# Early swaps sent position by position, and Pool's rotations held until the next position's gated part

## The chip, the cores and the metric

The kernel runs on 1 core of one Trainium2 chip. The metric is the device time of one execution in microseconds (us), smaller is better. The kernel before took 1418.38 us, the median of 3 runs (1417.85 to 1419.2).

## What is computed

The input x is 8 sequences of 256 tokens with 512 features. Three residual blocks follow one another, all in float32:

```python
x = x + 0.5 * ffn(layernorm(x))
x = x + attention(layernorm(x))
x = x + 0.5 * ffn(layernorm(x))
```

`ffn` is a dense 512 x 512 product plus low-rank experts: 28 experts of rank 8, of which each token takes its best two by the logits `xf @ gate_W.T`, weighted by a softmax over the two and by 2. `attention` has 32 query heads and 8 key and value heads of width 128, a causal mask and rotary position embedding on q and k; its weights are 4-bit codes (0 to 15, minus 8) with one scale per 128 input rows and output column. In the rotary step even and odd features of a head form pairs that are rotated by an angle of the position:

```python
re = xe * cos - xo * sin
ro = xo * cos + xe * sin
```

## The kernel before

**Stages.** The 2048 tokens are 16 tiles of 128, or 8 pairs (`PAIRS`). The first ffn runs over positions p = 0 to 7, one pair each (`ffn_position(0, p)` on TensorE L414, ScalarE L615, VectorE L874). Then the attention runs in 32 items (`ITEMS`), each one sequence under one key head with its four query heads. The second ffn again has 8 positions.

**One position of the first ffn.** TensorE forms logits and the low-rank product in one PSUM bank (`gate_lora`), then the 24 matmuls of the dense part; near their end it waits on `hg_done` and transposes the gated low-rank part `hg` (L437). VectorE meanwhile updates x with the result of the position ahead (L887), takes its statistics (L779), and runs two interleaved chains of small operations: `gate_steps` (the two best experts and their weights) and `root_steps` (the inverse root of the variance). The first chain ends with L859, which writes `hg` (it lies in vT) and raises `hg_done`; at position p its value becomes p + 1. After that VectorE splits results into high and low parts (L813), which read PSUM.

**Units.** The heads of q, k and v are made by units of 128 features over a duo of sequences (512 tokens): four products of converted codes and x, which TensorE runs as L482 and L483; ScalarE takes the first (L674) and VectorE adds the other three (L927, `chunks`). Five units run inside the first ffn, at the end of its positions 3 to 6:

```python
EARLY = {3: [K], 4: [Q, Q + 1], 5: [Q + 2], 6: [Q + 3]}
FIRST = [V, UNITS + K, UNITS + Q]
```

The three of `FIRST` follow behind position 7. The scores (L508) of item 0 wait for `rope_done` of 5 rotations.

**Rotation.** Even and odd features of a head are stored as two halves of 64 partitions. `swap_halves(r)` (L334) on SyncE's queue waits until the unit is complete (`ev_done`) and, as there are two swap buffers, until rotation r - 2 is done (`rope_done`); then it sends two DMAs that copy the halves crosswise into `swap`. `rotate(r)` (L1059) on Pool waits for them and issues three instructions of 128 x 512 (L1066, L1067, L1070), the last raising `rope_done`.

**Weight pieces.** `piece` (L314) on SyncE loads one piece of codes into one of 3 buffers `raw`, after the piece three places ahead in the list has been used. The order is six q pieces, then o pieces. The q pieces are converted by ScalarE at the end of positions 0 to 5 (L657). The first three o pieces are multiplied with their scales by VectorE at the end of position 6 (L938, `dequant`); later ScalarE splits them and Pool makes the low parts `w_lo` (`ready_lo`, L1077).

**Order of the queues.** Each engine runs its list in program order. SyncE before: all six q pieces, the o pieces 0 to 2, all swaps of the early units and of `FIRST`, the fourth o piece, and then the items' swaps and pieces. Pool before: it waits once for the constants, and then rotates in the order of the swaps.

Of the kernel before, what the change touches and what calls it, by code (L numbers as in the profile page):

```python
# [39 lines left out]
K, Q, V = 0, 1, 5  # L40
UNITS = 6
ROPED = 5
# [12 lines left out]
def units_of(i):  # L55

    j = i // 2 + 1
    if i % 2 == 0:
        n = [UNITS * j + Q + 1, UNITS * j + Q + 2, UNITS * j + Q + 3]
    else:  # L60
        n = [UNITS * j + V, UNITS * (j + 1) + K, UNITS * (j + 1) + Q]
    return [x if x < UNITS * JOBS else None for x in n]
# [3 lines left out]
EARLY = {3: [K], 4: [Q, Q + 1], 5: [Q + 2], 6: [Q + 3]}  # L66
FIRST = [V, UNITS + K, UNITS + Q]
FIRST_UNITS = [n for p in sorted(EARLY) for n in EARLY[p]] + FIRST
# [39 lines left out]
def ready_in(i):  # L108
    g, k = divmod(i, PER)
    if g + 1 < NKV:  # L110
        return [(kind, g + 1, x) for kind, x in READY.get(k, [])]
    return [("f", 0, f) for f in LAST_READY.get(k, [])]
# [7 lines left out]
RAWS, SCLS, SWAPS = 3, 4, 2  # L120


def build(nc, x_in, qkv_codes, o_codes, o_scales, qkv_scales, f_weights, cos_q, sin_q, cos_k, sin_k,
          mask_in, ident_in, iota_in, out):
    with ExitStack() as ctx:
# [3 lines left out]
        def sem(name):  # L129
            return ctx.enter_context(nc.semaphore(name))  # L130
# [84 lines left out]
        ge_done, hg_done, ht_done, hth_done, htl_done = (sem(n) for n in ("ge_done", "hg_done", "ht_done", "hth_done", "htl_done"))  # L215
# [34 lines left out]
        def f32(ap):  # L250
            return ap.bitcast(F32)

        def raw_slot(r):

            return r % RAWS, 16 * (r // RAWS + 1)

        def scl_slot(m):
            return m % SCLS, 16 * (m // SCLS + 1)
# [34 lines left out]
            at = ((j // DUOS) * UNITS + u) * DC + c  # L293
            return qks[:, at:at + 1]

        def roped_of(i):

            return [ROPED * (n // UNITS) + n % UNITS for n in units_of(i) if n is not None and n % UNITS != V]

        FIRST_ROPED = [ROPED * (n // UNITS) + n % UNITS for n in FIRST_UNITS if n % UNITS != V]  # L300

        block = ctx.enter_context(nc.Block())

# [1 line left out]
        def _(sp):  # L305
# [8 lines left out]
            def piece(kind, g, k):  # L314
                r = PIECE[kind, g, k]
                slot, _ = raw_slot(r)
                if r >= RAWS:
                    before = PIECES[r - RAWS]
                    m = OF_KIND[before] + 1
                    sp.wait_ge({"q": conv_done, "o": deq_done, "f": fl_done}[before[0]], m)  # L320
                if kind == "q":
                    sp.dma_start(raw[:, slot, :], qkv_codes[g * UNITS + k]).then_inc(raw_in[slot], 16)
                elif kind == "f":
                    sp.dma_start(raw[:, slot, :].bitcast(F32), f_weights[k]).then_inc(raw_in[slot], 16)
                else:
                    sp.dma_start(raw[:, slot, :], o_codes[g * REP + k]).then_inc(raw_in[slot], 16)
                    m = OF_KIND[kind, g, k]
                    if m >= SCLS:
                        sp.wait_ge(ow_done, m - SCLS + 1)
                    to, _ = scl_slot(m)  # L330
                    sp.dma_start(scl[:, to, :], o_scales[g * REP + k:g * REP + k + 1, :].to_broadcast([P, W]))\
                      .then_inc(scl_in[to], 16)

            def swap_halves(r):  # L334

                j, u = divmod(r, ROPED)
                n = UNITS * j + u
                slot, half = r % SWAPS, HD // 2
                sp.wait_ge(ev_done, 3 * n + 3)
                if r >= SWAPS:  # L340
                    sp.wait_ge(rope_done, r - SWAPS + 1)
                src = features(n)
                sp.dma_start(swap[0:half, slot, :], src[half:HD]).then_inc(swap_in[slot], 16)
                sp.dma_start(swap[half:HD, slot, :], src[0:half]).then_inc(swap_in[slot], 16)
# [11 lines left out]
                 (mask[:], mask_in), (qks[:], qkv_scales))  # L356
            for u in range(UNITS):
                piece("q", 0, u)
            for h in range(RAWS):
                piece("o", 0, h)  # L360
            for r in FIRST_ROPED:
                swap_halves(r)
            for h in range(RAWS, REP):
                piece("o", 0, h)
            for i in range(ITEMS):
                for r in roped_of(i):
                    swap_halves(r)
                if i + 1 < ITEMS:
                    for kind, g, k in ready_in(i + 1):
                        piece(kind, g, k)  # L370
# [686 lines left out]
        @block.gpsimd  # L1057
        def _(pool):
            def rotate(r):  # L1059
                j, u = divmod(r, ROPED)  # L1060
                q = features(UNITS * j + u).rearrange("p (b t) -> p b t", b=2)
                slot = r % SWAPS
                o = swap[:, slot, :].rearrange("p (b t) -> p b t", b=2)
                cos, sin = (cosk, sink) if u == K else (cosq, sinq)
                pool.wait_ge(swap_in[slot], 32 * (r // SWAPS + 1))
                pool.tensor_tensor(q, q, cos[:, :].unsqueeze(1).to_broadcast([P, 2, S]), ALU.mult).then_inc(cosm_done, 1)  # L1066
                pool.tensor_tensor(o, o, sin[:, :].unsqueeze(1).to_broadcast([P, 2, S]), ALU.mult).then_inc(sinm_done, 1)  # L1067
                pool.wait_ge(cosm_done, r + 1)
                pool.wait_ge(sinm_done, r + 1)
                pool.tensor_tensor(q, q, o, ALU.add).then_inc(rope_done, 1)  # L1070

            def ready_lo(kind, g, k):
                m = OF_KIND[kind, g, k]
                if kind == "o":
                    pool.wait_ge(owh_done, m + 1)
                    at = (g & 1) * GO + k * D
                    pool.tensor_tensor(w_lo[:, at:at + D], scl[:, scl_slot(m)[0], :], f32(w_hi[:, at:at + D]), ALU.subtract)\  # L1077
                        .then_inc(ow_done, 1)
                elif kind == "f":
                    pool.wait_ge(fh_done, m + 1)  # L1080
                    to = slice(k * W, (k + 1) * W)
                    pool.tensor_tensor(f_lo[1][:, to], f32(raw[:, raw_slot(PIECE[kind, g, k])[0], :]), f32(f_hi[1][:, to]),
                                       ALU.subtract).then_inc(fl_done, 1)

            pool.wait_ge(const_in, 16 * NDMA_CONST)
            for r in FIRST_ROPED:
                rotate(r)
            for h in range(RAWS):
                ready_lo("o", 0, h)
            for i in range(ITEMS):  # L1090
                if i == 0:
                    for h in range(RAWS, REP):
                        ready_lo("o", 0, h)
                for r in roped_of(i):
                    rotate(r)
                for kind, g, k in ready_in(i):
                    ready_lo(kind, g, k)
# [55 lines left out]
```

## Time and profile before

| what | value |
|---|---|
| median of 3 runs | 1418.38 us (1417.85 to 1419.2) |
| profiled execution | 1420.14 us, of which the span is 1418.3 us |
| mean granted TensorE clock | 0.992 of full speed |
| TensorE matmuls busy | 1362.8 us (96%) |
| VectorE busy | 1135.0 us (80%) |
| ScalarE busy | 876.3 us (62%) |
| Pool busy | 663.4 us (47%) |

The span is the time from the first to the last instruction of one profiled execution. A time such as 120.72 us counts from its start. The first ffn ends near 160 us, the items take the time to about 1300 us, the second ffn the rest. In a row of the order of time stand the start, the duration, the engine, the line of the code, the operation, what is written and read, shapes and count, and in brackets the idle time of the engine just before with what ended it. Busy shares are means over stages with different limits. A granted clock of 1.00 is TensorE's upper level, 2.4 GHz, and 0.5 its lower one, 1.2 GHz; a value between is a mix of both.

### The profile page before, as it was taken

The page shows a single profiled execution, that of the slowest core. Times are in us where ns is not written, and L with a number is a line of the kernel's source. Part 1 is how long each engine was busy: PE and PEld are TensorE (multiplying, and loading weights), DVE is VectorE, ACT ScalarE, POOL GpSimd, SP SyncE. Part 2 cuts the span into 40 slices and gives each one's busy share as a digit, 9 for nine tenths or more (in the row PEclk, how much of TensorE's full clock was granted, in tenths as well). Part 3 has the DMA queues.
Part 4 walks back from the last instruction along what each step waited for, and adds up shares of the span by engine and source line. Part 5 has one row for each costly group of instructions (what it writes and reads, how often), then busy time and mean ns, then how long its engine had stood idle before and what let it go on. Part 6 is the DMA issues. An engine that isn't in the chain of part 4 may idle for free.

```text
span 1418.3 us, 20529 instructions
## 1 busy us (share of the span) xinstructions
PE 1362.8 (96%) x6784; PEld 1101.6 (78%) x6784; DVE 1135.0 (80%) x2038; ACT 876.3 (62%) x2336; POOL 663.4 (47%) x524
## 2 busy tenths in 40 slices
PE   6987799999999999999999999999999999998998
PEld 5776577787778778787878777778887888877887
DVE  6677788888888888888888888888888888886664
ACT  5644466666666666666676666666766666666451
POOL 0004266555655565546555655565556555660000
PEclk9999999999999999999999999999999999999999
DMA  6001122222222222222222222222222222220011
GB/s 229 15 31 45 37 52 66 74 58 52 67 75 61 53 68 75 60 53 67 75 60 53 67 75 60 52 64 75 58 51 68 75 60 52 68 52 1 31 45 46
DMA packets 49577, 85.99 MB, mean 61 GB/s; under 512 B 7616, under 2 KB 8512, under 8 KB 49472
## 3 DMA queue, kind: packets, MB, share of 16 engines
q1 hardware_dynamic: 49472, 84.68, 22.0%
q8 instruction: 55, 0.90, 0.3%
q14 instruction: 50, 0.41, 0.1%
HBM read 38.52 MB, written 4.19 MB: 30 GB/s over the span
## 4 chain that ended last, share of the span: by engine, by line
PE 87%; DVE 8%; ACT 3%; issue 1%; DMA 0%; SPq 0%; DVEq 0%; ACTq 0%
PE ps L382 15%; PE ps L384 14%; PE ps L383 14%; PE ps L482 12%; PE ps L508 12%; PE ps L483 11%; PE ps L522 4%; DVE qT L927 2%; PE ps L515 2%; ACT qT L674 2%; PE ps L491 1%; DVE bn L779 1%; PE ps L388 1%; PE ps L437 1%; DVE x L887 1%
## 5 line engine op out<-in xcount | busy, mean ns | idle before, releaser
L482 PE MATMUL ps<-xT_hi,codes 128*128 128x512 f32 x768 | 329.0, 428 | 11.0 <-DVE vT L927 3.1
L927 DVE SCALAR_TENSOR_TENSOR qT<-ps,qks,qT 128x512 f32<-128x512 f32 x384 | 287.6, 749 | 56.1 <-ACT qT L674 28.5
L483 PE MATMUL ps<-xT_lo,codes 128*128 128x512 f32 x768 | 303.3, 395 | 0.0
L681 ACT ACTIVATE probs<-ps,nmax 128x128 f32<-128x128 f32 (+1 forms) x512 | 207.9, 422 | 113.0 <-DVE nmax L954 113.0
L1066 POOL TENSOR_TENSOR qT<-qT,cosq 128x512 f32<-128x512 f32 x128 | 165.6, 1294 | 233.6 <-DMA swap<-qT 233.4
L382 PE MATMUL ps<-w_hi,oT_hi 128*128 128x512 f32 (+1 forms) x544 | 228.8, 421 | 2.5 <-DVE oT_lo L813 2.5
L482 PEld LDWEIGHTS ps<-xT_hi,codes 128*128 128x128 f32 x768 | 144.7, 188 | 95.8 <-ACT qT L674 35.6
L597 ACT ACTIVATE oT_hi<-ps 128x512 fp32r<-128x512 f32 (+1 forms) x144 | 86.0, 597 | 209.9 <-PE ps L384 172.7
L384 PE MATMUL ps<-w_lo,oT_hi 128*128 128x512 f32 (+1 forms) x544 | 212.8, 391 | 0.0
L383 PE MATMUL ps<-w_hi,oT_lo 128*128 128x512 f32 (+1 forms) x544 | 212.4, 390 | 0.0
L1066 POOL TENSOR_TENSOR kT<-kT,cosk 128x512 f32<-128x512 f32 x32 | 41.4, 1295 | 354.6 <-DMA swap<-kT 354.6
L691 ACT ACTIVATE probs<-probs,rinv 128x128 f32<-128x128 f32 (+1 forms) x512 | 194.5, 463 | 9.3 <-DVE rinv L958 9.3
L508 PE MATMUL ps<-kT,qT 128*128 128x128 f32 (+1 forms) x1024 | 188.5, 327 | 0.0
L508 PEld LDWEIGHTS ps<-kT,qT 128*128 128x128 f32 x1024 | 164.4, 191 | 20.7
L1070 POOL TENSOR_TENSOR qT<-qT,swap 128x512 f32<-128x512 f32 x128 | 165.8, 1296 | 18.4
L813 DVE TENSOR_TENSOR oT_lo<-ps,oT_hi 128x512 fp32r<-128x512 f32 (+1 forms) x144 | 98.9, 687 | 92.0 <-ACT oT_hi L597 92.0
L1067 POOL TENSOR_TENSOR swap<-swap,sinq 128x512 f32<-128x512 f32 x128 | 165.1, 1290 | 0.0
L483 PEld LDWEIGHTS ps<-xT_lo,codes 128*128 128x128 f32 x768 | 145.8, 190 | 19.9
L813 DVE TENSOR_TENSOR pT_lo<-ps,pT_hi 128x512 fp32r<-128x512 f32 (+1 forms) x200 | 134.8, 705 | 8.0 <-ACT pT_hi L597 5.2
L597 ACT ACTIVATE pT_hi<-ps 128x512 fp32r<-128x512 f32 (+1 forms) x200 | 115.5, 611 | 18.9 <-PE ps L515 16.4
L954 DVE TENSOR_REDUCE nmax<-ps 128x4 f32<-128x512 f32 (+1 forms) x128 | 122.6, 958 | 4.4
L674 ACT ACTIVATE qT<-ps,qks 128x512 f32<-128x512 f32 x128 | 88.1, 689 | 58.7 <-PE ps L483 58.7
(97 smaller groups left out, 2438.6 us busy)
## 6 DMA issues: line engine op xcount, KB each, us to landing
swap<-qT SPq DMA_DIRECT2D x256, 128.0 KB, 2.3
raw<-qkv_codes SPq DMA_DIRECT2D x48, 256.0 KB, 2.9
raw<-o_codes SPq DMA_DIRECT2D x32, 256.0 KB, 2.9
scl<-o_scales SPq DMA_DIRECT2D x32, 256.0 KB, 3.3
swap<-kT SPq DMA_DIRECT2D x64, 128.0 KB, 2.3
out<-x SPq DMA_DIRECT2D x8, 512.0 KB, 2.8
x<-x_in SPq DMA_DIRECT2D x1, 2560.0 KB, 13.2
qT<-f_weights SPq DMA_DIRECT2D x8, 256.0 KB, 6.2
```

The source lines that it names most:

```text
L382: pe.matmul(to, a_hi, b_hi, start=first, stop=False, skip_group_check=True)
L383: pe.matmul(to, a_lo, b_hi, start=False, stop=False, skip_group_check=True)
L384: return pe.matmul(to, a_hi, b_lo, start=False, stop=last, skip_group_check=True)
L482: pe.matmul(to, codes[:, u, c, :], xT_hi[:, duo, c, :], start=True, stop=False, skip_group_check=True)
L483: pe.matmul(to, codes[:, u, c, :], xT_lo[:, duo, c, :], start=False, stop=True, skip_group_check=True).then_inc(p_done, 1)
L508: mm = pe.matmul(s_ps[:, at:at + w], qT[:, j & 1, h, s * S + t * P:s * S + (t + 1) * P], kT[:, j & 1, s * S:s * S + w], start=True, stop=T ...
L597: act.activation(to, src, ACT.Copy).then_inc(done, 1)
L681: mm = act.activation(probs[:, at:at + w], s_ps[:, at:at + w], ACT.Exp, bias=nmax[:, t, h:h + 1], accum_out=rsum[:, t, h:h + 1])
L691: mm = act.activation(probs[:, at:at + w], probs[:, at:at + w], ACT.Copy, scale=rinv[:, t, h:h + 1])
L813: dve.tensor_tensor(to, src, f32(hi), ALU.subtract).then_inc(done, 1)
L927: dve.scalar_tensor_tensor(out=to, in0=bank_of((n, c)), scalar=scale_of(n, c), in1=to, op0=ALU.mult, op1=ALU.add).then_inc(ev_done, 1)
L1066: pool.tensor_tensor(q, q, cos[:, :].unsqueeze(1).to_broadcast([P, 2, S]), ALU.mult).then_inc(cosm_done, 1)
```

## The change

The swaps of the early units are sent position by position: behind those of position 3 stands o piece 0, behind those of position 4 o piece 1, behind those of position 5 o piece 2, then those of position 6. Before, o pieces 0 to 2 stood ahead of all swaps. On Pool a wait is added ahead of the rotations of each position p of `EARLY`: `hg_done` of at least p + 2, which VectorE raises when the gated part of position p + 1 is written. The functions that list the swaps are merged into one, with the same content. The work itself, the DMAs and all other orders are the same.

```diff
-        def roped_of(i):
-
-            return [ROPED * (n // UNITS) + n % UNITS for n in units_of(i) if n is not None and n % UNITS != V]
-
-        FIRST_ROPED = [ROPED * (n // UNITS) + n % UNITS for n in FIRST_UNITS if n % UNITS != V]
+        def roped(units):
+
+            return [ROPED * (n // UNITS) + n % UNITS for n in units if n is not None and n % UNITS != V]
...
             for u in range(UNITS):
                 piece("q", 0, u)
-            for h in range(RAWS):
-                piece("o", 0, h)
-            for r in FIRST_ROPED:
+            for k, p in enumerate(sorted(EARLY)):
+                for r in roped(EARLY[p]):
+                    swap_halves(r)
+                if k < RAWS:
+                    piece("o", 0, k)
+            for r in roped(FIRST):
                 swap_halves(r)
             for h in range(RAWS, REP):
                 piece("o", 0, h)
...
             pool.wait_ge(const_in, 16 * NDMA_CONST)
-            for r in FIRST_ROPED:
+            for p in sorted(EARLY):
+                pool.wait_ge(hg_done, p + 2)
+                for r in roped(EARLY[p]):
+                    rotate(r)
+            for r in roped(FIRST):
                 rotate(r)
```

## Rows read from the trace of the kernel before

**Rows 1.** The page, busy time: engine, us (share of the span), instructions.
```profile
PE 1362.8 (96%) x6784; PEld 1101.6 (78%) x6784; DVE 1135.0 (80%) x2038; ACT 876.3 (62%) x2336; POOL 663.4 (47%) x524
```

**Rows 2.** Busy by stretch: us; PE, PEld, DVE, ACT, POOL; clock, DMA share, GB/s.
```profile
95.00:117.00 22.00, 20.00 (x101) 16.14 (x102) 15.16 (x44) 11.66 (x16) 0.00 (x0) 0.92 0.07 24
117.00:143.00 26.00, 19.60 (x109) 16.52 (x107) 20.50 (x41) 7.78 (x11) 15.16 (x12) 0.87 0.18 50
143.00:157.00 14.00, 10.48 (x51) 8.14 (x51) 9.57 (x32) 4.40 (x7) 3.84 (x3) 1.00 0.07 17
157.00:184.00 27.00, 18.75 (x68) 12.03 (x67) 20.98 (x37) 17.60 (x42) 11.33 (x9) 0.85 0.19 49
```

**Rows 3.** Waits in 0 to 330 us: waiter, releaser, total us, times, longest.
```profile
PE ps L437 <- DVE vT L859: 9.7, 5, 6.2
```

**Rows 4.** Order of time, SyncE's queue: the first swap.
```profile
115.67 0.52 SPq L343 DMA_DIRECT2D swap<-kT  x1
```

**Rows 5.** Order of time, VectorE, from position 3's tail through position 5.
```profile
75.63 2.47 DVE L927 SCALAR_TENSOR_TENSOR kT<-ps,qks,kT 128x512 f32<-128x512 f32 x3 [0.52 <-ACT kT L674]
...
97.63 2.46 DVE L927 SCALAR_TENSOR_TENSOR qT<-ps,qks,qT 128x512 f32<-128x512 f32 x3 [1.67 <-ACT qT L674]
...
104.18 0.17 DVE L787 TENSOR_SCALAR ln_v<-mv 128x4 f32<-128x4 f32 x1
...
107.37 0.69 DVE L859 TENSOR_TENSOR vT<-ps,gate 128x224 f32<-128x224 f32 x2
109.42 0.69 DVE L813 TENSOR_TENSOR oT_lo<-ps,oT_hi 112x512 fp32r<-112x512 f32 x1 [1.37 <-ACT oT_hi L597]
```

**Rows 6.** Order of time, Pool: first and last of four rotations, and the fifth.
```profile
119.91 1.28 POOL L1066 TENSOR_TENSOR kT<-kT,cosk 128x512 f32<-128x512 f32 x1 [119.47 <-DMA swap<-kT]
...
134.35 1.30 POOL L1070 TENSOR_TENSOR qT<-qT,swap 128x512 f32<-128x512 f32 x1
144.69 1.29 POOL L1066 TENSOR_TENSOR qT<-qT,cosq 128x512 f32<-128x512 f32 x1 [9.04 <-DMA swap<-qT]
```

**Rows 7.** Order of time, VectorE, positions 6 and 7.
```profile
120.72 0.49 DVE L787 TENSOR_SCALAR ln_v<-mv 128x2 f32<-128x2 f32 x1
...
123.93 1.32 DVE L834 TENSOR_TENSOR hot<-iota,topf 128x112 f32<-128x112 f32 x1
...
130.49 0.69 DVE L859 TENSOR_TENSOR vT<-ps,gate 128x224 f32<-128x224 f32 x2
133.00 0.69 DVE L813 TENSOR_TENSOR oT_lo<-ps,oT_hi 112x512 fp32r<-112x512 f32 x1 [1.82 <-ACT oT_hi L597]
...
146.33 0.93 DVE L787 TENSOR_SCALAR ln_v<-mv 128x2 f32<-128x2 f32 x1
...
150.74 0.69 DVE L859 TENSOR_TENSOR vT<-ps,gate 128x224 f32<-128x224 f32 x2
```

**Rows 8.** The page, DMA issues: count, KB each, median us to landing.
```profile
scl<-o_scales SPq DMA_DIRECT2D x32, 256.0 KB, 3.3
```

**Rows 9.** Order of time, TensorE, positions 5 to 7 and the first scores.
```profile
108.11 0.65 PE L437 MATMUL ps<-ident,vT 128*112 128x128 f32 x4
...
113.39 0.48 PE L482 MATMUL ps<-xT_hi,codes 128*128 128x512 f32 x1
...
131.24 1.10 PE L437 MATMUL ps<-ident,vT 128*112 128x128 f32 x4 [6.17 <-DVE vT L859]
...
137.72 0.48 PE L482 MATMUL ps<-xT_hi,codes 128*128 128x512 f32 x1
...
151.48 0.65 PE L437 MATMUL ps<-ident,vT 128*112 128x128 f32 x4 [1.70 <-DVE vT L859]
...
171.37 3.31 PE L508 MATMUL ps<-kT,qT 128*128 128x128 f32 x16
```

**Rows 10.** Order of time, VectorE, two lines that run beside Pool.
```profile
177.86 2.45 DVE L927 SCALAR_TENSOR_TENSOR qT<-ps,qks,qT 128x512 f32<-128x512 f32 x3
180.31 1.68 DVE L938 SCALAR_TENSOR_TENSOR scl<-raw,scl 128x512 f32<-128x512 int32 x1
```

More of the change, by code:

```diff
@@ L365, in _ @@
             for i in range(ITEMS):
-                for r in roped_of(i):
+                for r in roped(units_of(i)):
                     swap_halves(r)
@@ L1093, in _ @@
                         ready_lo("o", 0, h)
-                for r in roped_of(i):
+                for r in roped(units_of(i)):
                     rotate(r)
```

## The prediction

> **What bounds the kernel now.** I read the page first. TensorE is busy 96% of the 1418.3 us span [rows 1], so nearly everywhere a change on another engine is worth nothing, and only the stretches where TensorE itself stands still are to be won. The busy time by position shows where these are [rows 2]: in 95 to 117 us (position 5 of the first feed-forward part) TensorE is busy 20.0 of 22 us, with Pool idle; in 117 to 143 (position 6) it is busy 19.6 of 26 us, the granted clock falls to 0.87, and Pool is busy 15.2 us; in 143 to 157 (position 7) it is busy 10.5 of 14 us with 3.8 us of Pool. After that come the last eviction, the first scores and the items. The list of waits names the wait [rows 3]: TensorE's transposes of the gated part (L437) waited for VectorE's L859 9.7 us in 5 times, and 6.2 of these in one piece.
>
> The order of time shows why that piece is long. SyncE holds the first swap, of kT, until 115.67 [rows 4], although kT was complete at 75.63 + 2.47 = 78.1 [rows 5]. It stands behind the third piece of o, which waits for the conversion of the last q codes at the end of position 5. So four rotations run back to back on Pool from 119.91 to 134.35 + 1.30 = 135.65, 3.94 us each [rows 6], and the fifth from 144.69. The four lie on VectorE's gate and root chain of position 6. From L787 to L859 that chain takes 107.37 - 104.18 = 3.19 us in position 5, where Pool rests [rows 5], and 130.49 - 120.72 = 9.77 us in position 6 [rows 7]. Its small operations are not slower work: L834 takes 1.32 us, about one Pool instruction's length, for 112 elements a partition. Position 7 takes 150.74 - 146.33 = 4.41 us with one rotation beside it [rows 7].
>
> **What the change does to each engine.** SyncE: the same 16 DMAs (two for each of three pieces and five swaps), in another order. kT's swap goes out at about 78.2, the two of position 4 once their chunks are evicted (97.63 + 2.46 = 100.1 for the second [rows 5]), that of position 5 near 118, that of position 6 as before. Piece o 1 now stands behind the swaps of position 4 (about 101) and piece o 2 behind that of position 5 (about 119.5; before, it leaves just ahead of kT's swap at 115.67 [rows 4]). Their reader is the dequantisation at the end of position 6, near 134 in the new time. Adding 5 us for issue and landing (the scales land 3.3 us after their issue [rows 8]), I leave 9 us of cover, so the cost is 0. Without the cover VectorE would stop there in front of the update L887 and of everything in position 7, us for us. The swap waits for earlier rotations (two swap buffers) are met: the swap of position 5 needs the second rotation, which ends near 112.
>
> Pool: each rotation now waits for the gated part of the position behind its own. The first starts when position 4's is written, at about 86.1 (position 5's is at 107.37 + 0.69 = 108.06 [rows 5], and a position with units takes 22 us [rows 2]), the second and third at 108.1, one after the other, to 108.1 + 2 x 3.94 = 116.0. The fourth follows position 6's gated part, the fifth position 7's. Behind each waiting instruction stand only later rotations and then w_lo of the o pieces. Their first outside user is the scores at 171.37 [rows 9], which need five rotations. By my times the fifth ends near 142.7 + 3.9 = 146.6, against a new time of the scores of about 162.8: 16 us of cover, cost 0. Without it TensorE waits us for us.
>
> VectorE: it has lost Pool's neighbourhood in the gate chains of positions 6 and 7, and got it in the tails of positions 4 to 7. The third rotation ends at 116.0, and the first small operation of position 6 is at 120.72 [rows 7], 4.7 us later. What lies in the tails are splits and evictions that read PSUM. They cost the same beside Pool: L813 of oT_lo takes 0.69 us at 133.00 inside a rotation [rows 7] and 0.69 us at 109.42 without one [rows 5], and three chunks of L927 take 2.45 us inside two rotations [rows 10] against 2.46 us alone [rows 5]. L938, whose inputs both lie in SBUF, takes 1.68 us beside Pool [rows 10]. It stands at the end of position 6, where Pool will rest (the fourth rotation ends near 128.6). So 0 for the tails. From below I exclude a gain there, as the durations agree to 0.01 us. From above the bound is the slower rival.
>
> **The sum.** Three terms.
> (1) Position 6's chain: 120.72 + 3.19 = 123.91, written at 123.91 + 0.69 = 124.60. TensorE comes free at 131.24 - 6.17 = 125.07 [rows 9], after that, so the whole stall goes and TensorE's own work is late next: 6.17 us.
> (2) The clock. After the stall the transposes L437 take 1.10 us in place of 0.65, and it is 137.72 - 131.24 = 6.48 us to the first projection matmul against 113.39 - 108.11 = 5.28 us in position 5 [rows 9]. That is TensorE at 1.2 GHz (granted clock 0.87 over the stretch, 1.00 in the next [rows 2]) after 6 us of standing still. Without the stall it stays at 2.4 GHz, as it did through the same part of position 5: 1.20 us.
> The Trainium skill, "TensorE: Matmul & The Clock Gate", section on the HAM clock gate, has the throttled clock as the default state that activity releases. By it too this term belongs to the stall and comes back with it; were the slow clock due to the place and not to the idleness, the gain would be 1.2 us smaller.
> (3) Position 7's chain: 146.33 + 3.19 = 149.52, written at 150.21, and TensorE's L437 0.05 us behind, as at 108.06 to 108.11: 150.26 instead of 151.48 [rows 9]. TensorE would be ready at 151.48 - 1.70 = 149.78, so 0.5 us of the stall stays, with the chain late: 1.22 us. Between 137.72 and 146.33 nothing touches Pool, so it moves as a block.
> Sum 8.59 us. Behind position 7 the order of all engines is as before (the rotations of the FIRST units and w_lo still follow their swaps), TensorE is the bound, and the gain reaches the end. The profiled execution took 1420.14 us, its span 1418.3 and 1.84 around it; its new value would be 1411.6. It stands 1.76 above the median of the runs, 1418.38, from which I subtract: 1409.8.
>
> **Bounds.** Term (1) can't exceed the stall. If a rotation's edge still meets a small operation, one Pool instruction (1.3 us) is lost. The clock stays open on both sides: it is 0.85 in 157 to 184 [rows 2], and all that work comes 8.6 us earlier. A slow stretch is worth about 1.2 to 1.5 us by term (2); one can vanish there, or another come. Own range of the forecast: 1408.0 to 1411.6.
>
> **Rivals.**
> A. Partial gain: something else is late next in position 6 or 7, or the clock gives back what it brought. Without terms (2) and (3), and with one more slow stretch of 1.2 us later, 6.17 - 1.2 = 5.0 us stay: 1413.4. For it speaks that 124.60 and 125.07 are only half a microsecond apart and that ScalarE's normalisation of the same position has to be squeezed in; against it, that position 5 runs this very order with no stall at L437. Range 1411.6 to 1414.6.
> B. The change doesn't do what it says: the swaps still come late, or the waits let three rotations pile up in position 6's gate chain. With one of four gone, about a quarter of 9.77 - 3.19 = 6.58 us comes back, 1.6 us: 1416.7. Against it: in the new order the only wait in front of kT's swap, once the sixth q piece is sent, is its own, and each semaphore value is one that VectorE reaches in every position.
> C. Slower: Pool also holds VectorE's operations that read PSUM. Beside the new rotations lie 13 of them: oT_lo, pT_lo and xT_lo after rotation 0; these, a second xT_lo and the first chunk beside rotations 1 and 2; three beside rotation 3, two beside rotation 4. At L938's excess, 1.68 - 0.68 = 1.0 us each (0.68 being L813 of the same size), they cost up to 13 us on the path of their positions, net 4.4 us slower: 1422.8. It decides from nine held operations on. [rows 7, 10] show none held.
> The Trainium skill, "SBUF — State Buffer", section on the two separate sides, gives the pair shared by VectorE and GpSimd as an exclusive lock for a whole instruction, taken on VectorE's side only by two-port modes or two SBUF inputs. By that rule the 13 operations run free and C falls; the rows agree (L938 held, L927 and L813 not), so it lowers C's chance and leaves the sum.
>
> **How the numbers follow.** Forecast 0.80, A 0.12, B 0.06, C 0.02. About 0.2% (2.8 us, so 1415.5 and 1421.2) is what a measurement of this kernel can tell from no change. Faster: forecast and A, and a little of B, 0.93. Same: the rest of B and a mild C, 0.05. Slower: 0.02. The range holds the forecast's own and the upper neighbour A for the most part, with the clock on the lower side: 1407.6 to 1413.2.
>
> **What would show it.** Right: rotations at about 86, 108, 112, near 125 and near 143; L787 to L859 about 3.2 us in positions 6 and 7; no stall over 1 us at L437; full clock through position 6; L813 and L927 unchanged beside the rotations; the first scores about 8.6 us earlier. Wrong: L813 above 0.8 us in a tail, a wait of L938 for o 2, a new stall at xh2 or at the update, or further slow-clock stretches between 150 and 185 us.

## The result, and the profile after

| | before | changed |
|---|---|---|
| median | 1418.26 us (4 runs) | 1407.77 us (1406.43 to 1408.67, 4 runs) |
| profiled execution, its span | 1420.14, 1418.3 us | 1408.41, 1406.6 us |
| Pool busy | 663.4 us | 663.4 us |

The ratio is 0.9921, with a 95% interval of 0.9906 to 0.9936: 0.8% faster. The forecast was 1409.8, a gain of 8.6 us; the gain is 10.5 us. Applied to the 1418.38 us from which the forecast started, the ratio gives 1407.2, 0.4 us under the lower end of the range. So the direction and the three priced terms came as described, and the gain as a whole was larger. By how little the range was missed has to be said too: the measured median itself, 1407.77, and the upper part of the interval (1418.38 x 0.9936 = 1409.3) lie inside the forecast range, and so does the repetition below (ratio 0.9935). The first comparison alone doesn't show that the true gain lies beyond the range.

Line numbers of the changed kernel are one higher from TensorE's part on (L437 is L438, L859 is L860). The page, busy time (answers [rows 1]):

```profile
PE 1359.1 (97%) x6784; PEld 1099.7 (78%) x6784; DVE 1126.3 (80%) x2038; ACT 877.0 (62%) x2336; POOL 663.4 (47%) x524
```

Busy time by stretch (position 5, 6, 7, and the passage to item 0; us, busy of PE, PEld, DVE, ACT and POOL, granted clock, DMA share, GB/s), answering [rows 2]:

```profile
94.00:116.00 22.00, 19.80 (x99) 16.10 (x100) 15.15 (x44) 11.68 (x16) 7.61 (x6) 0.92 0.17 48
116.00:134.00 18.00, 17.50 (x106) 14.74 (x105) 13.22 (x40) 7.79 (x11) 3.82 (x3) 1.00 0.15 45
134.00:148.00 14.00, 11.71 (x60) 9.22 (x59) 8.71 (x33) 4.94 (x9) 3.82 (x3) 1.00 0.08 19
148.00:175.00 27.00, 19.13 (x82) 12.87 (x81) 22.26 (x39) 18.23 (x45) 11.92 (x10) 0.87 0.19 49
```

Position 6, where TensorE was busy 19.6 of 26 us at a clock of 0.87, takes 18 us with 17.5 busy at full clock. Position 5 carries 7.6 us of Pool and is no longer for it. The edges of these stretches are whole microseconds set by hand, so the gain is read from single starts further down and not from their lengths.

The order of time of SyncE's queue and of Pool (answers [rows 4] and [rows 6]):

```profile
77.33 0.52 SPq L341 DMA_DIRECT2D swap<-kT  x1
...
95.20 0.47 SPq L341 DMA_DIRECT2D swap<-qT  x1
```
```profile
85.41 1.29 POOL L1067 TENSOR_TENSOR kT<-kT,cosk 128x512 f32<-128x512 f32 x1 [84.97 <-DVE vT L860]
...
107.35 1.29 POOL L1067 TENSOR_TENSOR qT<-qT,cosq 128x512 f32<-128x512 f32 x1 [17.97 <-DVE vT L860]
...
111.27 1.31 POOL L1067 TENSOR_TENSOR qT<-qT,cosq 128x512 f32<-128x512 f32 x1
...
123.90 1.29 POOL L1067 TENSOR_TENSOR qT<-qT,cosq 128x512 f32<-128x512 f32 x1 [8.65 <-DVE vT L860]
...
141.93 1.29 POOL L1067 TENSOR_TENSOR qT<-qT,cosq 128x512 f32<-128x512 f32 x1 [14.07 <-DVE vT L860]
```

Each rotation waits for L860, not for its swap; only the second of position 4 follows directly on another rotation. The order of time of VectorE (answers [rows 5] and [rows 7]):

```profile
108.65 0.69 DVE L814 TENSOR_TENSOR oT_lo<-ps,oT_hi 112x512 fp32r<-112x512 f32 x1 [1.38 <-ACT oT_hi L598]
...
119.94 0.17 DVE L788 TENSOR_SCALAR ln_v<-mv 128x2 f32<-128x2 f32 x1
...
123.13 0.69 DVE L860 TENSOR_TENSOR vT<-ps,gate 128x224 f32<-128x224 f32 x2
...
137.98 0.17 DVE L788 TENSOR_SCALAR ln_v<-mv 128x2 f32<-128x2 f32 x1
...
141.16 0.69 DVE L860 TENSOR_TENSOR vT<-ps,gate 128x224 f32<-128x224 f32 x2
```

The chain takes 3.19 us in position 6 and 3.18 in position 7, against 9.77 and 4.41. The split at 108.65 runs inside a rotation and takes 0.69 us. The order of time of TensorE (answers [rows 9]):

```profile
107.33 0.65 PE L438 MATMUL ps<-ident,vT 128*112 128x128 f32 x4
...
124.13 0.60 PE L438 MATMUL ps<-ident,vT 128*112 128x128 f32 x4
...
129.35 0.48 PE L483 MATMUL ps<-xT_hi,codes 128*128 128x512 f32 x1
...
141.91 0.65 PE L438 MATMUL ps<-ident,vT 128*112 128x128 f32 x4 [0.46 <-DVE vT L860]
...
161.41 2.78 PE L509 MATMUL ps<-kT,qT 128*128 128x128 f32 x16
...
171.85 0.50 PE L483 MATMUL ps<-xT_hi,codes 128*128 128x512 f32 x1 [1.17 <-DVE v_lo L814]
...
176.87 1.05 PE L509 MATMUL ps<-kT,qT 128*128 128x128 f32 x8
...
1278.05 1.91 PE L509 MATMUL ps<-kT,qT 128*128 128x128 f32 x8
...
1297.06 1.26 PE L389 MATMUL ps<-ident,qT 128*128 128x128 f32 x8
```

The same places in the kernel before, as far as [rows 9] don't have them:

```profile
182.65 0.76 PE L482 MATMUL ps<-xT_hi,codes 128*128 128x512 f32 x1 [1.56 <-DVE v_lo L813]
...
189.28 1.05 PE L508 MATMUL ps<-kT,qT 128*128 128x128 f32 x8
...
1290.90 1.06 PE L508 MATMUL ps<-kT,qT 128*128 128x128 f32 x8
...
1308.81 1.18 PE L388 MATMUL ps<-ident,qT 128*128 128x128 f32 x8
```

Laid side by side, these starts give the account of the two profiled executions:

| place | before | changed | earlier | step | forecast |
|---|---|---|---|---|---|
| L437 of position 5 | 108.11 | 107.33 | 0.78 | 0.78 | 0 |
| L437 of position 6 | 131.24 | 124.13 | 7.11 | 6.33 | 6.17 |
| first projection matmul behind it | 137.72 | 129.35 | 8.37 | 1.26 | 1.20 |
| L437 of position 7 | 151.48 | 141.91 | 9.57 | 1.20 | 1.22 |
| first scores | 171.37 | 161.41 | 9.96 | 0.39 | 0 |
| second item's scores | 189.28 | 176.87 | 12.41 | 2.45 | 0 |
| last scores | 1290.90 | 1278.05 | 12.85 | 0.44 | 0 |
| transposes behind the items | 1308.81 | 1297.06 | 11.75 | -1.10 | 0 |
| end of the span | 1418.3 | 1406.6 | 11.7 | -0.05 | 0 |

The three forecast terms are 8.79 us against 8.59. What was not forecast is the rest, 2.9 us in these two executions: 0.78 up to position 5, 2.84 between position 7 and the second scores, and -0.7 behind them. The first of these stands in full ahead of every changed instruction: L437 of position 3 comes at 68.23 before and L438 at 67.42 in the changed kernel, and the first moved swap leaves at 77.33. Of the 2.84 us, 0.39 stand ahead of the first scores, 0.84 between them and the projection matmul at 182.65 (171.85 in the changed kernel), and 1.61 between that matmul and the second scores. The experiments ask what these are.

### The profile page after: what moved, and what is told of

It reads as the page before. It is cut to its first block, busy times and chain, and to the rows that moved or that the text cites. A ratio compares the mean times of both kernels' runs of the same rounds, so it can differ in the third digit from the quotient of the medians.

```text
span 1406.6 us, 20532 instructions
## 1 busy us (share of the span) xinstructions
PE 1359.1 (97%) x6784; PEld 1099.7 (78%) x6784; DVE 1126.3 (80%) x2038; ACT 877.0 (62%) x2336; POOL 663.4 (47%) x524
## 4 chain that ended last, share of the span: by engine, by line
PE 88%; DVE 7%; ACT 3%; issue 1%; DMA 0%; SPq 0%; DVEq 0%; ACTq 0%
PE ps L383 15%; PE ps L385 15%; PE ps L384 15%; PE ps L483 12%; PE ps L509 12%; PE ps L484 11%; PE ps L523 4%; DVE qT L928 2%; PE ps L516 2%; ACT qT L675 2%; PE ps L492 1%; DVE bn L780 1%; PE ps L389 1%; PE ps L438 1%; DVE x L888 0%
```

## Experiments

Each kernel below was compared with runs of the kernel before on its own chip.

### The change once more

No edit.

> The changed kernel once more. Theory (the gain has three parts: 8.8 us in positions 6 and 7 that the change makes, 0.8 us from an earlier start that is chance, about 2.5 us at item 0 from the slow-clock stretch at 182 to 186 us that is gone): 1406.5 to 1409 us; the distance of L438 of position 5 to the start of the trace varies by some tenths (107.3 to 108.2 us), while the distance from it to L438 of position 7 is 34.6 us each time. If the 0.8 us belongs to the change, L438 of position 5 is at 107.3 again, 0.8 us ahead of the kernel before.

Measured: 1410.06 us against 1419.37, ratio 0.9935 (0.9918 to 0.9951), a gain of 9.3 us. L438 of position 5 comes at 108.00, of position 7 at 142.55: 34.55 us, as in the first profile (34.58; 43.37 before). So the sum of the three terms repeats to some hundredths, and the 0.78 us at the start don't. L437 of position 3, which no edit of this study precedes except the delays below, lies anywhere from 67.13 to 68.59 us in the ten profiles without a delay: the start scatters by 1.5 us. The executions of this kernel run from 1405.47 to 1410.49, which is wider than the 1.35 us between the three runs of the kernel before from which I had started.

### SyncE's part alone

```diff
             for p in sorted(EARLY):
-                pool.wait_ge(hg_done, p + 2)
                 for r in roped(EARLY[p]):
                     rotate(r)
```

> SyncE's new order alone, Pool without the waits on hg_done: rotations start as soon as their swap has landed (near 80, 98, 102, 120 and 136 us). Theory (Pool beside the gate chains costs what one or two Pool instructions last, in each position): the chains of positions 4, 5, 6 and 7 take 4.4 to 5.5 us in place of 3.2, each puts 1.2 to 2.3 us on TensorE's stall at L438, 6 to 8 us are lost against the change: 1413 to 1416 us. Rival (earlier swaps are all that counts, since each position has at most two rotations): 1407 to 1409 us.

Measured: 1415.89 us, ratio 0.9980 (0.9970 to 0.9991), and 5.8 us slower than the whole change by the medians. The order of time of TensorE:

```profile
87.19 0.65 PE L438 MATMUL ps<-ident,vT 128*112 128x128 f32 x4 [1.91 <-DVE vT L860]
...
110.92 0.65 PE L438 MATMUL ps<-ident,vT 128*112 128x128 f32 x4 [1.74 <-DVE vT L860]
...
129.61 0.65 PE L438 MATMUL ps<-ident,vT 128*112 128x128 f32 x4 [1.72 <-DVE vT L860]
...
148.66 0.65 PE L438 MATMUL ps<-ident,vT 128*112 128x128 f32 x4 [1.69 <-DVE vT L860]
```

A stall of 1.7 to 1.9 us stands in each of four positions, and the chain from L788 to L860 takes 4.51, 4.38, 5.34 and 4.42 us in place of 3.2. A single rotation started in the wrong place costs over a microsecond, and spreading them isn't enough: the rival, by which earlier swaps are all that counts, falls.

### Pool's part alone

```diff
-            for k, p in enumerate(sorted(EARLY)):
+            for h in range(RAWS):
+                piece("o", 0, h)
+            for p in sorted(EARLY):
                 for r in roped(EARLY[p]):
                     swap_halves(r)
-                if k < RAWS:
-                    piece("o", 0, k)
```

> Pool's waits alone, SyncE in the old order, so no swap leaves ahead of 115 us. Theory: the first three rotations still run from 119.9 to 131.7 us over position 6's chain, which stays at 9.8 us; the fifth leaves position 7's chain, worth 1.2 us: 1416.5 to 1417.5 us. Rival (the waits bring the gain and the order of the swaps is of no use): below 1411 us.

Measured: 1414.92 us, ratio 0.9971 (0.9961 to 0.9981), 1.6 us faster than the near end of what I expected. The order of time of TensorE:

```profile
131.75 1.10 PE L438 MATMUL ps<-ident,vT 128*112 128x128 f32 x4 [6.31 <-DVE vT L860]
...
151.05 0.65 PE L438 MATMUL ps<-ident,vT 128*112 128x128 f32 x4 [0.41 <-DVE vT L860]
```

Position 6 keeps its whole stall, as expected: the waits are met before the swaps have left. Position 7's stall falls from 1.70 to 0.41. The rest is once more behind position 7: from there to the second scores it takes 34.95 us, where the kernel before takes 37.80. So this surplus comes with the old order of the swaps too. The two parts alone gain 2 to 3 per mille each, the whole 6.5 to 8: neither part does much without the other. The profiles say it more cleanly, free of what comes behind position 7: from the transposes of the gated part (L437 or L438) of position 3 to those of position 7 it takes 83.25 us in the kernel before, 80.68 with SyncE's part, 82.46 with Pool's part and 74.49 with both, so 2.6 and 0.8 us alone and 8.8 us together.

### The three dequantisations moved

```diff
-                if p == PAIRS - 2:
-                    for h in range(RAWS):
-                        dequant("o", 0, h)
...
                 if behind and not last:
                     for t in range(2):
+                        if p == PAIRS - 1 and t == 1:
+                            for h in range(RAWS):
+                                dequant("o", 0, h)
                         hand_on(2 * p - 2 + t, xt2_ps)
```

> The changed kernel with the three dequantisations (L938 of before) moved from the end of position 6, where they stand ahead of the update of x and TensorE waits 1.55 us for it, into position 7 ahead of VectorE's last split, where VectorE idles 3.06 us. Theory (the stall at the update and the 0.46 us at L438 of position 7 both go): 2.0 us less than the change, 1405 to 1407 us. Rival (the first of them meets the fifth rotation there and the split gets late): within 0.5 us of the change or slower.

Measured: 1407.43 us, 0.4 us above the range that I expected, ratio 0.9923 (0.9908 to 0.9939); 2.6 us under the change on the same chip by the medians, though the intervals overlap. Position 5's L438 to position 7's takes 32.79 us, 1.8 less: the stall at the update is gone, that of 0.46 at L438 stayed at 0.45. But its span, 1406.4 us, is only 1.6 us shorter than that of the repeated changed kernel, and the profile shows where the surplus can be lost. The order of time of VectorE, Pool and TensorE, each in a fence:

```profile
168.60 1.76 DVE L942 SCALAR_TENSOR_TENSOR scl<-raw,scl 128x512 f32<-128x512 int32 x1
```
```profile
160.74 1.27 POOL L1067 TENSOR_TENSOR kT<-kT,cosk 128x512 f32<-128x512 f32 x1 [16.90 <-DMA swap<-kT]
...
168.53 5.44 POOL L1078 TENSOR_TENSOR w_lo<-scl,w_hi 128x512 fp32r<-128x512 f32 x4
```
```profile
171.02 0.79 PE L483 MATMUL ps<-xT_hi,codes 128*128 128x512 f32 x1 [1.63 <-DVE v_lo L814]
...
177.59 1.05 PE L509 MATMUL ps<-kT,qT 128*128 128x128 f32 x8
```

The fourth dequantisation (L938 of before) starts 0.07 us behind Pool's first w_lo, is held for that whole instruction, v_lo comes late behind it, and TensorE stands still for 1.63 us and then takes 0.79 us for a matmul, at the lower clock (granted 0.50 from 171 to 174 us; the changed kernel has 1.00 in these three microseconds, behind its own stall at 171.85). The stretch behind position 7 takes 37.74 us, as in the kernel before, though this kernel has both parts of the change.

### The kernel before, delayed by one, two and four instructions

```diff
                 dve.wait_ge(x_in_pair[p], 16)
+                for q in range(2 if p == 0 else 0):
+                    dve.bn_stats(spare[:, q, :], x[:, 0:D])
                 for k in range(2):
```

> The kernel before with one statistics instruction of VectorE (0.65 us, result unused) added ahead of all else it does, so that everything comes some 0.6 us later and nothing else is different. Theory (the stretch from L437 of position 7 to the second item's scores takes 35 or 38 us by where the slow-clock stretches fall, whatever the kernel's order): the run is 0.6 us slower, give or take 2.5, and the stretch is either near 35.0 or near 37.8 us; over the three delays both values turn up. Rival (the extra 2.5 us belong to the change): the stretch takes 37.8 us in all kernels with the old order.

> As with one, with two instructions, 1.3 us later. Theory: the stretch from L437 of position 7 to the second scores is near 35.0 or near 37.8 us, not the same in all three delays. Rival: 37.8 us.

> As with one, with four instructions, 2.6 us later. Theory: near 35.0 or near 37.8 us, not the same in all three delays. Rival: 37.8 us.

Measured: 1419.69, 1420.70 and 1421.87 us against 1419.03. The stretch takes 37.84, 37.78 and 37.83 us: the short value did not turn up. By my own words that spoke for the rival, that the 2.5 us belong to the change. Against it already stood Pool's part alone, which has the old order of the swaps and 34.95 us; the run with the filled stall, below, has the old order of both queues. What the three did show is the pattern. In all, L938 starts 7.92 to 8.02 us behind Pool's L1066 of kT, and the first scores take 3.3 us in place of 2.8.

### The kernel before, with v_lo first in item 0

```diff
-                if i == 0:
-                    for h in range(RAWS, REP):
-                        dequant("o", 0, h)
                 for kind, g, k in ready_in(i):
                     dequant(kind, g, k)
                 if i % 2 == 0:
...
                              v_hi[:, :, :].rearrange("p t d -> p (t d)"), vl_done)
+                if i == 0:
+                    for h in range(RAWS, REP):
+                        dequant("o", 0, h)
```

> The kernel before with one exchange on VectorE in item 0: v_lo (L813) ahead of the dequantisation of the fourth o piece (L938), which Pool's w_lo and rotations hold for up to 1.1 us and for which TensorE waits 1.56 us at 182.65. Theory (that hold gives the late value of the stretch): the stall at v_lo falls below 0.7 us, the slow stretch at 182 us doesn't come, the stretch from L437 of position 7 to the second scores is 35 us or less, 1 to 2.5 us off the whole. Rival (the clock alone sets it): 37.8 us still turns up.

Measured: 1418.44 us against 1419.03, ratio 0.9994 (0.9985 to 1.0004): by the clock of the whole not told from nothing. Its profile, the order of time of TensorE and of VectorE:

```profile
150.99 0.65 PE L437 MATMUL ps<-ident,vT 128*112 128x128 f32 x4 [1.68 <-DVE vT L859]
...
170.89 3.16 PE L508 MATMUL ps<-kT,qT 128*128 128x128 f32 x16
...
186.51 1.05 PE L508 MATMUL ps<-kT,qT 128*128 128x128 f32 x8
```
```profile
179.68 0.66 DVE L813 TENSOR_TENSOR v_lo<-ps,v_hi 128x512 fp32r<-128x512 f32 x1
180.25 1.26 DVE L938 SCALAR_TENSOR_TENSOR scl<-raw,scl 128x512 f32<-128x512 int32 x1
```

The stretch takes 35.52 us, with v_lo ahead of the dequantisation, no stall at v_lo and a granted clock of 1.00 between 180 and 188 us (the kernel before has 0.62 from 182 to 185 us and 0.72 from 185 to 187). So the hold of L938, with the slow clock that follows it, makes 2.3 of the 2.8 us in the profiles, and they can be had without the change. The medians show 0.6 us of them. Why not more stays open: the profile is one execution, and other executions of the kernel before may have had the short value already (they run from 1415.6 to 1421.3 us on this chip).

### The stall filled with work

```diff
-                            pe.wait_ge(hg_done, n)
                             early_read(phase, p - 1, 2)
+                            for q in range(22 if (phase, p) == (0, 6) else 0):
+                                pe.matmul(ht_ps, tokens(phase, t, 0)[0], f_hi[phase][:, F_BASE[0]:F_BASE[0] + D],
+                                          start=True, stop=True, skip_group_check=True)
+                            pe.wait_ge(hg_done, n)
```

> The kernel before, with 22 matmuls of 512 columns without use that TensorE runs in position 6 while it waits for the gated part (their result is overwritten by the transposes behind them). The stall stays as work. Theory (the slow clock behind the stall comes from TensorE's standing still): full clock at L437 and behind it, L437 takes 0.65 us in place of 1.10, and from it to the first projection matmul 5.3 us in place of 6.48: 1.2 us less than the kernel before. Rival (the slow clock belongs to the place): 6.4 us again and no gain.

Measured: 1417.42 us against 1420.03, ratio 0.9988 (0.9979 to 0.9998). The order of time of TensorE:

```profile
124.56 5.15 PE L436 MATMUL ps<-w_hi,pT_hi 128*128 128x512 f32 x22
130.95 0.65 PE L440 MATMUL ps<-ident,vT 128*112 128x128 f32 x4 [1.25 <-DVE vT L862]
...
136.23 0.48 PE L485 MATMUL ps<-xT_hi,codes 128*128 128x512 f32 x1
```

In this edit the wait for the last chunk of the unit ahead (`early_read`) moves in front of the wait for `hg_done`, at every position, so that the added matmuls, which write into the PSUM bank of the transposes, stand behind it. 22 matmuls cover 5.15 us of the stall, and 1.25 us of it stay. With the stall filled, L437 takes 0.65 us and the way to the projection 136.23 - 130.95 = 5.28 us, exactly position 5's, in place of 6.48. The granted clock is 1.00 from 124 to 137 us, where the kernel before has 0.79 and then 0.67. Term (2) of the sum is a consequence of TensorE's standing still. This kernel has the old order of SyncE and of Pool in every respect, and its stretch behind position 7 takes 34.97 us: that settles the question of the delays. The short value isn't a property of the change.

### The changed kernel delayed

The same edit as in the delays, with two instructions, on the changed kernel.

> The changed kernel delayed by two statistics instructions of VectorE at its start, about 1.3 us. Theory (what decides the stretch from L438 of position 7 to the second scores is whether L939 starts within 7.8 us of Pool's L1067 of the first kT rotation behind position 7): the stretch is near 35.1 us if L939 starts ahead of 7.8 us, near 37.8 us if behind; whichever comes, the rule holds. 1.3 us slower than the change, or 4 us in the second case.

Measured: 1407.82 us, ratio 0.9920 (0.9902 to 0.9938). The changed kernel without the delay was not run on this chip, so the 1.3 us of the delay can't be checked. The dequantisation starts 171.27 - 164.05 = 7.22 us behind Pool's instruction and the stretch takes 34.99 us, as the rule has it; this profile didn't come near the edge at which the rule would be tried. All profiles that keep item 0's order, sorted by this distance:

| kernel | first scores, us | L938 behind Pool's L1066 | stall at v_lo | position 7 to second scores |
|---|---|---|---|---|
| stall filled | 2.78 | 7.08 | 1.19 | 34.97 |
| changed | 2.78 | 7.11 | 1.17 | 34.96 |
| Pool's part | 2.78 | 7.11 | 1.15 | 34.95 |
| changed, delay 2 | 2.78 | 7.22 | 1.04 | 34.99 |
| changed, again | 2.78 | 7.37 | 0.89 | 35.09 |
| SyncE's part | 2.82 | 7.51 | 0.76 | 35.25 |
| dequantisations moved | 3.23 | 7.86 | 1.63 | 37.74 |
| before, delay 1 | 3.32 | 7.92 | 1.56 | 37.84 |
| before | 3.31 | 7.93 | 1.56 | 37.80 |
| before, delay 2 | 3.33 | 8.01 | 1.46 | 37.78 |
| before, delay 4 | 3.35 | 8.02 | 1.45 | 37.83 |

Pool's w_lo starts 7.8 us behind that same instruction (180.17 - 172.38 in the kernel before). The order of time of Pool there in the kernel before, of VectorE behind [rows 10]'s dequantisation, and of VectorE in the changed kernel:

```profile
172.38 1.26 POOL L1066 TENSOR_TENSOR kT<-kT,cosk 128x512 f32<-128x512 f32 x1 [23.71 <-DMA swap<-kT]
...
178.93 1.28 POOL L1070 TENSOR_TENSOR qT<-qT,swap 128x512 f32<-128x512 f32 x1
180.17 5.43 POOL L1077 TENSOR_TENSOR w_lo<-scl,w_hi 128x512 fp32r<-128x512 f32 x4
```
```profile
181.91 0.68 DVE L813 TENSOR_TENSOR v_lo<-ps,v_hi 128x512 fp32r<-128x512 f32 x1
```
```profile
169.90 1.29 DVE L939 SCALAR_TENSOR_TENSOR scl<-raw,scl 128x512 f32<-128x512 int32 x1
171.12 0.68 DVE L814 TENSOR_TENSOR v_lo<-ps,v_hi 128x512 fp32r<-128x512 f32 x1
```

The dequantisation is held in both kernels. In the changed one it starts 0.71 us ahead of Pool's w_lo (170.61), waits for the end of the rotation's last instruction, gets in between the two and ends after 1.29 us. In the kernel before it starts 0.14 us behind w_lo's first instruction and waits for that whole one. Free of Pool the same instruction takes 0.66 us (at 188.13 in the changed kernel). Eleven profiles of eleven keep to this rule; nine of them were at hand when I wrote it down, and the two that came later lie well on the short side.

The table by itself would bear another reading: the first scores are slow in just the five kernels with the long stretch, so the clock alone might make it. The two kernels with v_lo first speak against that. Their first scores are slow too (3.16 us, and 3.29 us in the first kernel of the next section), and with the stall at v_lo gone their stretches take 35.52 and 35.64 us.

What shifts the distance is when the first scores end. Pool's instruction comes 20.90 us behind L437 of position 7 in the kernel before and 20.88 us behind L438 in the changed one, practically the same. The dequantisation comes 0.84 us earlier, of which 0.39 are the earlier start of the scores and 0.45 come behind that start, where the scores take 0.53 us less. Counted from position 7, the scores end at 22.10 to 22.79 us in the six kernels with the short stretch and at 23.13 to 23.34 us in the five with the long one. Their duration is TensorE's clock: granted 1.00 from 161.4 to 165 us in the changed kernel, 0.84 from 171.3 to 175 us in the kernel before.

### Both edits, and a third

The first kernel is the changed one with the dequantisations moved and v_lo first. The second adds, at position 8:

```diff
-            for n in FIRST[:1]:
+            for n in FIRST[:2]:
                 first_chunk(n)
             ffn_position(0, PAIRS)
-            for n in FIRST[1:]:
+            for n in FIRST[2:]:
                 first_chunk(n)
...
+                if phase == 0 and last:
+                    for f in FIRST[:1]:
+                        chunks(f)
                 if not first:
                     dve.wait_ge(ffn_done, n - 1)
...
                     variances(c, lo, hi)
-                if phase == 0 and last:
-                    for f in FIRST[:1]:
-                        chunks(f)
```

> The changed kernel with both edits on VectorE: the three dequantisations in position 7, and v_lo ahead of the fourth dequantisation in item 0. Theory: L438 of position 5 to that of position 7 takes 32.8 us as in the first edit alone (34.6 in the change), and position 7 to the second scores 35 to 35.5 us, so the 2 us of the first edit now reach the end: 1405 to 1407 us. Rival (the late value comes back by the clock): 37.8 us and no faster than the change.

> As the one before, and at position 8 the three chunks of the V unit stand ahead of VectorE's update of x, statistics and root, and ScalarE takes the first chunk of the next unit ahead of its root and normalisation. Theory: TensorE's stall of 3.1 us behind the V unit shrinks to under 1 us, part of it comes back at the next units, which wait for the same engine: 1 to 2.5 us less than the one before. Rival (VectorE's sum of work up to the first scores is what counts): within 0.5 us of it.

Measured: 1406.17 us, ratio 0.9902 (0.9885 to 0.9918), and 1406.18 us, ratio 0.9901 (0.9885 to 0.9918). The first has 32.78 us from position 5 to 7 and 35.64 us to the second scores, as expected, and comes out lowest of all with the second. It beats the kernel before for certain. That it beats the changed kernel isn't shown: by the ratios (0.9921 and 0.9935) it would be 3 to 5 us, but these come from different chips and the first interval (0.9906 to 0.9936) overlaps its own; on the same chip only the delayed changed kernel stands beside it, 1.65 us slower, and two such instructions made the kernel before 1.67 us slower by the medians. The second takes 2.25 us off the stretch behind position 7 (33.39 us), but the whole is no faster than the first, where I had expected 1 to 2.5 us; the two profiled spans differ by 0.3 us. The order of time of TensorE at the end of the items, first of the one and then of the other:

```profile
1277.41 1.05 PE L509 MATMUL ps<-kT,qT 128*128 128x128 f32 x8
...
1295.32 1.03 PE L389 MATMUL ps<-ident,qT 128*128 128x128 f32 x8
```
```profile
1275.73 1.91 PE L509 MATMUL ps<-kT,qT 128*128 128x128 f32 x8
...
1294.71 1.41 PE L389 MATMUL ps<-ident,qT 128*128 128x128 f32 x8
```

The last scores take 1.91 us at the lower clock (granted 0.50 from 1275 to 1278 us) in place of 1.05 at the upper one (1.00 from 1277 to 1279 us), and the way from them to the transposes 18.98 us in place of 17.91. The changed kernel has 19.01 there, the kernel before 17.91, and the changed kernel with the delay 16.51. This is the -1.10 us of the account: a second place where the clock takes or gives about a microsecond for any version.

## Why the prediction was off

**What bounds the kernel, and what the change does.** Right. The rotations came at 85.4, 107.4, 111.3, 123.9 and 141.9, where 86, 108, 112, 125 and 143 were forecast, and the two parts alone showed that both are needed: with the swaps alone the chains take 4.4 to 5.3 us, with the waits alone position 6 keeps 6.31 us of stall.

**Terms (1) to (3).** Right in size: 6.33, 1.26 and 1.20 us against 6.17, 1.20 and 1.22. Term (2) was a claim on a cause, and the filled stall bore it out to 0.01 us. The Trainium skill ("TensorE: Matmul & The Clock Gate", section on the HAM clock gate) has activity release the lower clock. The traces agree: behind the stall L437 takes 1.10 us, and 0.65 us where matmuls fill it.

**The tails at nothing.** Right. oT_lo takes 0.69 us inside a rotation in the changed kernel. The cover for the o pieces and for the scores held; no new wait showed.

**"Behind position 7 the order of all engines is as before, and the gain reaches the end."** This step failed. The order is as before, but the time isn't carried over unchanged: this passage stood in the sum with nothing, and the stretch to the second scores took 2.84 us less in the compared profiles. I had the row of the hold in hand, L938 with 1.68 us [rows 10], and used it only as a price for other places. I didn't ask whether it stood on the path where it was, what waited behind it (v_lo, and TensorE for 1.56 us at 182.65), and how close it was to a shorter hold: 0.14 us. The stall itself is only 0.39 us shorter in the changed kernel (1.17 for 1.56 us). The larger part, 1.61 us, lies behind it, where TensorE runs at the lower clock in the kernel before and at the upper one in the changed kernel. That the shift past this edge came out in the change's favour was luck: nothing in the prediction aimed at it. And what was measured is one profile of each kernel; moved v_lo alone brought 2.3 us in its profile and 0.6 us by the medians, so how much of the 10.5 us comes from here in the runs without a profile stays open.

**The bounds.** The clock's share behind position 7 was put at 1.2 to 1.5 us for one slow stretch, either way. What measured out is 2.84 us behind position 7 (2.3 of them the hold with the slow stretch that follows it), 1.1 to 2.5 us at the end of the items, and 1.5 us of scatter at the start. Together they reach beyond the lower end, 2.2 us under the forecast, while the upper end stood 3.4 us above it. The range was also set by three runs within 1.35 us; 23 runs of the same kernel on one chip spread over 5.4 us.

**The rivals.** A (partial gain) had its mirror image: something gave more, not less. B and C did not occur. Of the rivals none let the gain grow on its way, and the case that did so was missing.

So of the 10.5 us that the first comparison shows, 8.8 us are the change's own by mechanism, and the repetition with 9.3 us is nearer to that. How often the kernel before has the long value behind position 7 can't be read from runs without a profile. Its fastest execution, 1415.38 us, lies 4.8 us under the profiled one of 1420.14; an estimate of what the short values of both places are worth, 2.84 us behind position 7 and 17.91 - 16.51 = 1.4 us at the end of the items, is 4.2 us, so some executions may well have had both. The profiles of it and of its three delayed forms show the long value each time, and the three of the changed kernel (first, again, delayed) the short one each time. So in practice the change may bring the short one more often; that isn't shown, and why the clock under the first scores differs was not settled.

## What to carry to other kernels

In this kernel, instructions of Pool beside a chain of small VectorE operations cost about a microsecond for each operation that met one (L834 took 1.32 us in place of 0.28), and VectorE work that reads PSUM cost nothing more beside them (0.69 us for oT_lo either way). So look whether Pool's work can move from the first to the second, and hold it there with a semaphore of the chain itself; releasing it early is not the same. When a gain is carried to the end through a passage where engines hand over, look there for a hold (a VectorE instruction that must wait for one of Pool's) that is just met or just missed, price its whole consequence, the stall and the clock behind it, and put it into the range on both sides. And a median of three runs doesn't show the scatter of a kernel: repeat it before a bound of a few tenths is drawn.

## What the runs showed of the hardware that was not expected

- A VectorE operation with both inputs in SBUF that comes 0.07 to 0.24 us too late for a gap between two Pool instructions waits for a whole further one: the dequantisation took 1.58 to 1.76 us in five profiles. Where it was ready 0.3 to 0.7 us before the gap, it waited for the gap and took 0.88 to 1.32 us in six; without Pool it takes 0.66 us.
- The Trainium skill ("SBUF — State Buffer", section on the two separate sides) has the lock held for a whole instruction. The traces agree: the end of the held operation jumps by about one Pool instruction (1.2 us) when its start passes the gap. Here that, with the clock behind it, turned a difference of 0.8 us in the arrival into 2.1 to 2.3 us of the stretch, by the profiles with and without v_lo first.
- 22 matmuls without use in a stall of TensorE made the kernel faster by 0.12% (0.02 to 0.21%); 1.20 us stand right behind them in the profile, where the granted clock was 1.00.
- The same 8 scores near the end of the items take 1.05 or 1.91 us, in kernels whose instructions there are the same, by the level of the clock (granted 1.00 or 0.50).
